# Attention by query chunk of both images in one turn, instead of image by image, in a vision-transformer block

**Trace summary.** How to read it: one execution, slowest core, us unless ns; L and a number is a source line. 1 busy time by engine, 2 the same in 40 slices (tenths; PEclk the granted TensorE clock), 3 DMA queues, 4 the chain that set the end, 5 groups by cost and what they waited for, 6 DMA issues and landing times.

```text
span 365.8 us, 4625 instructions; the slowest of 8 cores (357.6 to 365.8 us)
## 1 busy us (share of the span) xinstructions
PE 316.8 (87%) x1643; PEld 199.4 (55%) x1643; DVE 237.5 (65%) x477; ACT 173.3 (47%) x328; POOL 96.4 (26%) x106
## 2 busy tenths in 40 slices
PE   2999769999999999661779979997996998999996
PEld 1363426766776666521567455654554654665563
DVE  3337767888888888556797952772573767655552
ACT  1599725445444554123257024447667446434441
POOL 8001452555444445000520001121411121010210
PEclk9999989999999999975678955998989999899999
DMA  7996000000000000000000000000000000000000
GB/s 157 321 231 132 4 0 0 2 0 2 0 0 3 1 2 0 1 0 0 2 1 0 2 0 0 2 0 2 0 0 2 1 3 0 0 9 15 1 14 9
DMA packets 4438, 8.37 MB, mean 23 GB/s; under 512 B 2528, under 2 KB 3232, under 8 KB 4288
## 3 DMA queue, kind: packets, MB, share of 16 engines
q1 hardware_dynamic: 4416, 8.09, 9.2%
HBM read 7.68 MB, written 0.40 MB: 22 GB/s over the span
## 4 chain that ended last, share of the span: by engine, by line
PE 67%; DVE 19%; ACT 7%; DMA 2%; issue 2%; POOL 0%; SPq 0%; DVEq 0%; ACTq 0%
PE P L726 17%; PE P L1104 9%; PE P L775 6%; PE P L764 5%; DVE mx L1657 4%; PE P L1006 4%; PE P L1129 3%; PE P L1126 3%; PE P L963 3%; PE P L1019 3%; DMA x1f<-in_patches 2%; PE P L783 2%; PE P L712 2%; PE P L1117 1%; PE P L982 1%
## 5 line engine op out<-in xcount | busy, mean ns | idle before, releaser
L726 PE MATMUL P<-x1f,fw 128*128 128x512 f32 (+1 forms) x104 | 52.5, 590 | 3.8 <-DVE x1f L1462 1.9
L1657 DVE TENSOR_REDUCE mx<-P 112x1 f32<-112x336 f32 (+5 forms) x80 | 34.0, 479 | 12.9 <-PE P L966 9.4
L1380 ACT ACTIVATE su<-P 128x448 f32<-128x448 f32 (+3 forms) x48 | 23.8, 499 | 37.0 <-PE P L1104 34.7
L1104 PE MATMUL P<-xm,wmh 128*128 128x448 f32 (+3 forms) x96 | 36.0, 377 | 3.6 <-ACT su L1380 1.8
L1327 ACT ACTIVATE pt<-P 112x672 f32<-112x672 f32 (+3 forms) x44 | 26.2, 644 | 23.0 <-PE P L1006 22.8
L1769 DVE TENSOR_TENSOR hh<-su,P 128x448 f32<-128x448 f32 (+3 forms) x48 | 26.4, 561 | 11.8 <-ACT su L1380 10.2
L1104 PE MATMUL P<-xm,wml 128*128 128x448 f32 (+3 forms) x96 | 33.0, 346 | 0.0
L638 POOL TENSOR_SCALAR_AFFINE_SELECT pt<-pt 112x224 f32<-112x224 f32 x28 | 11.2, 407 | 77.9 <-ACT pt L1327 77.7
L963 PE MATMUL P<-kx,qx 128*112 128x336 f32 (+4 forms) x80 | 29.4, 416 | 2.0 <-DVE mx L1657 1.4
L579 POOL TENSOR_TENSOR prod<-t,si 128x512 f32<-128x512 f32 (+1 forms) x13 | 15.7, 1205 | 54.1 <-ACT t L1182 54.1
L1182 ACT ACTIVATE si<-P,fraw 128x512 f32<-128x512 f32 (+1 forms) x26 | 17.2, 663 | 21.5 <-PE P L726 21.5
(11 more groups left out here) (230 smaller groups left out, 643.2 us busy)
## 6 DMA issues: line engine op xcount, KB each, us to landing
x1f<-in_patches SPq DMA_DIRECT2D x2, 768.0 KB, 12.2
mraw<-in_w SPq DMA_DIRECT2D x2, 724.0 KB, 18.0
x1f<-in_patches SPq DMA_DIRECT2D x1, 832.0 KB, 13.9
con<-in_con SPq DMA_DIRECT2D x1, 823.0 KB, 15.4
rope<-in_rope SPq DMA_DIRECT2D x1, 588.0 KB, 16.1
x1f<-in_patches SPq DMA_DIRECT2D x1, 512.0 KB, 9.0
own<-in_own SPq DMA_DIRECT2D x1, 392.0 KB, 10.5
w<-in_w SPq DMA_DIRECT2D x1, 384.0 KB, 18.6
```

What stands on the lines that cost most here:

```text
L726: return mm(P[:, bank, 0:GROUP_W[g]], weights, moving, start=first, stop=last)
L1104: last = mm(P[0:m, b + n % 2, 0:width(c)], w[:, o:o + m], xm[j][:, tok_cols(c)], start=(w is wmh), stop=(w is wml))
L1380: nc.scalar.activation(su[0:r, n % 2, 0:w], P[0:r, 2 + n % 2, 0:w], ACT.Silu).then_inc(S["silu_done"], 1)
L1657: V.reduce_max(part, flat[0:TP, o:o + k1 - k0], axis=AX.X).then_inc(S["smax_read"], 1)
```

**Old kernel.**

- median of 3 runs: 365.44 us (364.61 to 366.55)
- profiled execution, slowest core: span 365.8 us (all cores: 357.6 to 365.8 us)
- mean granted TensorE clock, slowest core: 0.919
- PE busy: 316.8 us (87%)
- DVE busy: 237.5 us (65%)
- ACT busy: 173.3 us (47%)
- POOL busy: 96.4 us (26%)

**Computes.**

```python
h = _rmsnorm(x, ln1_w)
q, k, v = ...                                   # 4 query heads, 2 key-value heads, rotary on q and k
scores = jnp.einsum('bhtd,bhsd->bhts', q, k) / jnp.sqrt(jnp.float32(HD))
causal = jnp.tril(jnp.ones((Tx, Tx), dtype=bool))
scores = jnp.where(causal[None, None], scores, jnp.float32(-1e+30))
att = jax.nn.softmax(scores, axis=-1)
y = jnp.einsum('bhts,bhsd->bhtd', att, v).transpose(0, 2, 1, 3).reshape(Bx, Tx, Cx)
x = x + y @ wo.T
flat = _rmsnorm(x, ln2_w).reshape(-1, Cx)
probs = jax.nn.softmax(flat @ router_w.T, axis=-1)
```

**Modification.** The attention's stages take both images in one turn. `maxima` runs through 80 fills; the first 16 go round four banks, all later ones round two. `shift` is called once for each of the four chunks, as soon as that chunk's maxima are there; the transposes are done twice, to two sets of partitions, so that ScalarE writes the rows of heads 0 and 1 and VectorE those of heads 2 and 3. The pieces of `scores` go by chunk (4 pieces, then 7, for each image), and each chunk's sums are saved and inverted when it ends. The sums of `after` stay in the chunk's own bank.

The diff, cut to its core:

```diff
@@ -322,11 +323,9 @@
 
         def second_pass(recall, memory, prepare, maxima, shift, scores, after, route, spread, experts, finish):
 
-            in_turn(MEMORY_TURN, o=recall(), m=memory(0), n=memory(1), p=prepare(0), q=prepare(1), x=maxima(0))
-            in_turn(SCORE_TURN, u=shift(0), s=scores(0), x=maxima(1), t=shift(1))
-            in_turn(SCORE_TURN2, s=scores(1), a=after(0), r=route(0), w=spread(0))
-            in_turn(EXPERT_TURN, e=experts(0), a=after(1), r=route(1), v=spread(1))
-            in_turn(EXPERT_TURN2, e=experts(1), f=finish(0), g=finish(1))
+            in_turn(MEMORY_TURN, o=recall(), m=memory(0), n=memory(1), p=prepare(0), q=prepare(1))
+            in_turn(SECOND_TURN, x=maxima(), u=shift(), s=scores(), a=after(0), b=after(1), r=route(0), k=route(1),
+                    w=spread(0), v=spread(1), e=experts(0), g=experts(1), f=finish(0), h=finish(1))
 
 
         signals = {
...
@@ -479,9 +478,8 @@
         }
         SP = [{name: sem(f"{name}_{i}") for name in in_prepare} for i in range(OWN)]
 
-        RING = [[0, 1, 2, 3], [4, 5]]
+        WO_BANK = [7, 0]
         AFTER_BANK = [4, 0]
-        DEN_BANK = [4, 6]
 
         def qk_bank(i, c):
             return 4 * i + (0 if c else 2)
@@ -491,7 +489,7 @@
 
         OWN_FROM = 4
         OWN_BANK = [4 + (OWN_FROM + 2 + i) % 4 for i in range(OWN)]
-        SHIFT_BANK = [6, 4]
+        CHUNK_BANK = [6, 7]
         SPREAD_BANK = [4, 0]
         XT_BANK = B_GRAD
         QUERY_BANK = [B_Z1, B_KMV]
...
@@ -943,115 +942,116 @@
                            stop=True).then_inc(S[f"spread{c}_ps"], 1)
                     yield
 
-            def maxima(i):
+            def maxima():
 
 
                 pe.wait_ge(S["qx_zero"], 2 * OWN)
...
+                f = 0
+                for i in range(OWN):
+                    pe.wait_ge(SP[i]["rows0_ready"], 3)
+                    pe.wait_ge(SP[i]["rows1_ready"], 3)
+                    for qt in range(NT):
+                        for h in range(NH):
+                            for k0, k1 in key_chunks(qt):
+
+                                if f == FIRST_FILLS:
+                                    pe.wait_ge(SP[1]["rows0_ready"], 3)
+                                    pe.wait_ge(SP[1]["rows1_ready"], 3)
+                                if fill_again(f):
+                                    pe.wait_ge(S["smax_read"], fill_again(f))
+                                wide = max(k1 - k0, LEAST)
+                                diag = max(k0, qt * TP)
+                                o = fill_bank(f) * BANK - k0
+                                last = mm(flat[0:TP, o + k0:o + k0 + wide], qx[i][:, h, qt * TP:(qt + 1) * TP],
+                                          kx[i][:, h // 2, k0:k0 + wide], start=True, stop=diag >= k1)
+                                if diag < k1:
+                                    last = mm(flat[0:TP, o + diag:o + k1], idb[:],
+                                              maskb[:, diag - qt * TP:k1 - qt * TP], start=False, stop=True)
+                                last.then_inc(S["smax_ps"], 1)
+                                f += 1
+                                yield
+
+            def shift():
+
+                for i in range(OWN):
+                    for c, (t0, t1) in enumerate(CHUNKS):
+
+                        if c == 0:
+                            pe.wait_ge(S["smax_read"], FILLS * i + FIRST_FILLS)
+                        else:
+                            pe.wait_ge(S["max_ready"], i + 1)
+
+                        if i == 0:
+                            pe.wait_ge(S["recall_silu2"], 2)
+                            for k in range(2):
+                                pe.wait_ge(SP[1][f"rows{k}_ready"], 3)
+                        else:
+                            pe.wait_ge(S["den_log"], c + 1)
+                        if i and c:
+                            pe.wait_ge(S["wo_used"], 1)
+                        for t in range(t0, t1):
+                            for r in (64, 96):
+                                last = mm(P[r:r + 32, CHUNK_BANK[c], (t - t0) * TP:(t - t0 + 1) * TP], mx[i][:, t, :],
+                                          ident[0:TP, 0:TP], start=True, stop=True)
+                        last.then_inc(S["mxt_ps"], 1)
+                        yield
+
+            def scores():
 
                 def weights(n):
 
-                    kb, q0, q1 = PIECES[n]
+                    i, c, kb, q0, q1 = PIECES[n]
                     for hp in range(2):
                         m = 2 * n + hp
-                        if n == 0:
-
-                            pe.wait_ge(S["mrow_act"], 4 * i + 2 * hp + 2)
-                            pe.wait_ge(S["mrow_dve"], 4 * i + 2 * hp + 2)
+                        if first_of_chunk(n):
+
+                            pe.wait_ge(S[("mrow_act", "mrow_dve")[hp]], 2 * (2 * i + c) + 2)
 
                         if m >= 2:
-                            pe.wait_ge(S["exp_done"], 22 * i + m - 1)
+                            pe.wait_ge(S["exp_done"], m - 1)
                         for j in range(2):
                             first_q = min(q0, q1 - LEAST)
                             last = mm(P[0:TP, (m % 2) * 2 + j, 0:q1 - first_q], kx[i][:, hp, kb * TP:(kb + 1) * TP],
                                       qx[i][:, 2 * hp + j, first_q:q1], start=True, stop=True)
                         last.then_inc(S["st_ps"], 1)
 
-                def values(n):
-
-                    kb, q0, q1 = PIECES[n]
-
-                    pe.wait_ge(S["exp_done"], 22 * i + 2 * n + 2)
+                def values(n, diagonals):
+
+                    i, c, kb, q0, q1 = PIECES[n]
+
+                    pe.wait_ge(S["exp_done"], 2 * n + 2)
                     if q0 == kb * TP:
-                        pe.wait_ge(S["diag_done"], 14 * i + 2 * kb + 2)
-                    c = q0 >= 448
+                        pe.wait_ge(S["diag_done"], 2 * diagonals)
                     for h in range(NH):
-                        last = mm(P[32 * h:32 * h + 32, 6 + c, q0 - 448 * c:q1 - 448 * c], v1[i][:, kb, h // 2, :],
-                                  pt[0:TP, kb % 2, h, q0:q1], start=(kb == 0), stop=(kb == (6 if c else 3)))
+                        last = mm(P[32 * h:32 * h + 32, CHUNK_BANK[c], q0 - 448 * c:q1 - 448 * c], v1[i][:, kb, h // 2, :],
+                                  pt[0:TP, n % 2, h, q0:q1], start=(kb == 0), stop=last_of_chunk(n))
                     last.then_inc(S["pv_ps"], 1)
 
...
+                diagonals = 0
+                for n, (i, c, kb, q0, q1) in enumerate(PIECES):
+                    weights(n)
+                    if not first_of_chunk(n):
+                        values(n - 1, diagonals)
+                    diagonals += q0 == kb * TP
+                    yield
+                    if last_of_chunk(n):
+                        values(n, diagonals)
+                        yield
 
             def after(i):
 
-                b = AFTER_BANK[i]
-                if not i:
-                    pe.wait_ge(S["mrow_act"], 4 * OWN)
-                    pe.wait_ge(S["mrow_dve"], 4 * OWN)
-
-                pe.wait_ge(S["pv_saved"], 2 * i + 2)
                 for c in range(2):
-                    mm(P[:, DEN_BANK[i] + c, 0:width(c)], con[:, C_DEN:C_DEN + 128], pv[:, tok_cols(c)], start=True,
+
+                    pe.wait_ge(S["pv_saved"], 2 * i + c + 1)
+                    mm(P[:, CHUNK_BANK[c], 0:width(c)], con[:, C_DEN:C_DEN + 128], pv[:, tok_cols(c)], start=True,
                        stop=True).then_inc(S["den_ps"], 1)
-                yield
+                    yield
 
                 pe.wait_ge(S["yn_ready"], 2 * i + 2)
                 if i:
                     pe.wait_ge(S["wts_ready"], 2)
-                tiled(b, lambda t: yn[:, t * TP:(t + 1) * TP], wo[:], S["wo_ps"])
+                tiled(WO_BANK[i], lambda t: yn[:, t * TP:(t + 1) * TP], wo[:], S["wo_ps"])
                 yield
 
             def route(i):
@@ -1060,6 +1060,8 @@
 
 
                 pe.wait_ge(S["xd2_ready"], i + 1)
+                if not i:
+                    pe.wait_ge(S["smax_read"], FILLS * OWN)
                 transposes(turned(xd2), 128, b, S["xd2_ps"])
                 yield
...
@@ -1296,45 +1298,46 @@
                         spread_rows(act, copy, i, o, c)
                     yield
 
...
+            def maxima():
+                yield
+
+            def shift():
+
+                for n in range(2 * OWN):
+                    i, c = n // 2, n % 2
+
+                    act.wait_ge(S["mxt_ps"], n + 1)
+                    for h in range(2):
+                        nc.scalar.activation(qx[i][64:96, h, tok_cols(c)], P[64:96, CHUNK_BANK[c], 0:width(c)], ACT.Copy,
+                                             scale=con[64:96, C_MAXROW + h:C_MAXROW + h + 1]
+                                             ).then_inc(S["mrow_act"], 1)
+                    yield
+
+            def scores():
+
```

(166 more changed lines are left out.)

8 lines of the change are left out of this document (removed).

**Effect.** Run time went up by 3.8%.

The kernel with the change took 379.73 us (378.36 to 380.06, 4 runs), the kernel before, beside it, 365.83 us (364.61 to 366.55): 1.0379 times the time, with a 95% interval of 1.0347 to 1.0412. It is 13.9 us slower; 358.0 us had been forecast.

A forecast was written before the change was run, and what follows sets the result against it. No engine bounds it for long: VectorE paces lone maxima, TensorE awaits shift rows, then limits from 229 us. Attention terms (45 us for covered maxima and pieces the largest) sum to 74 us, 7.5 less than 81.7: 358.0 us, range 350.5 to 364.8.

The forecast's parts named there:

- work priced at the rate of the best stretch: Attention, 64 maxima beside scores: with 22 pieces priced from a 17.9 us stretch at 41 to 49 us, say 45.
- 12.5 us for the other matmuls, VectorE's waits and the last pieces: Attention: image 0's matmuls about 5 us, VectorE's in-order waits about 4.5 us, last seven pieces about 3 us, as estimates.
- the 3 us that it added for them: End of the attention: the last seven pieces, without maxima beside them, cost about 3 us, as an estimate.
- the 5 us for image 0's matmuls: TensorE's queue in the attention: image 0's normalisation, output projection and routing matmuls add about 5 us by estimate.
- The gain that was counted on: Start of the attention: only the first 16 maxima stay alone, 6.4 us, where image 0's 40 took 15.9 us.
- four shifts, transposes included: Attention's shifts: 56 transposes cost 5.3 us; four shifts replace two, each leaving about 1.2 us open (5 us).
- The stage behind: Expert stage behind the attention: claimed to be the same, as was the work ahead of 195 us.
- The rival that was named: Attention turn: lockstep lowers the clock, 40 us of TensorE work near 0.6, about 371 us; chance of slower 0.11.

**Why the prediction was wrong.**

**The main cause.** The kernel became 13.9 us slower because the same work stands in a worse order in the engines' in-order queues. With nothing but the order of the steps changed (half a piece of scores between the maxima instead of a whole one, image 1's divisions behind image 0's router, and image 0's divisions a step later on VectorE) the same kernel took 369.61 us instead of 379.73 us: 10.1 of the 13.9 us came back (by the ratios to the kernel before, 2.9 of 3.8 per cent). The first of these edits alone gave 371.97 us, the second alone 374.27 us, and the third alone 377.85 us, which can't be told from no change. Part of what came back is clock: compared at the same granted clock, the first edit shortens the attention by about 4 us; the second shortens the way from the last sums to the experts by 3.0 us on every core.

**The step that failed: work priced at the rate of the best stretch.** The forecast took the rate of a stretch in which TensorE was never idle, 28 maxima and 8 pieces of scores in 17.9 us, and priced the 64 maxima and 22 pieces that the change leaves at 45 us; with 12.5 us for the other matmuls, VectorE's waits and the last pieces it came to 57.5 us. On the slowest core this part took 71.3 us. That rate did not belong to the work but to its order: there, two fills followed each half piece, and VectorE read two banks while TensorE did the half piece. The change put three fills, or eight, in a row on two banks, and the chain of waits then alternates between a fill and a reduction of 0.46 to 0.58 us. Back in half pieces, with the same number of instructions, the two stretches that had three fills in a row became 1.8 and 2.0 us shorter at the same granted clock, and the one that had two became no shorter. The rate was also one at a granted clock of 1.00, which the four stretches of the kernel after did not have on that core (0.82, 0.84, 0.91 and 0.76).

**The pieces without maxima were priced at that rate too.** Of the 17.9 us of the well-filled stretch, 9.5 us were fills, so its 8 pieces cost 8.4 us, and seven pieces 7.4 us by the forecast's rate (an estimate); with the 3 us that it added for them it had 10.4 us, and a share of the 5 us for image 0's matmuls. The last seven pieces took 17.9 us, 2.6 us each, and putting the steps in a better order did not shorten them (20.3 us with their shift, before and after that edit). The kernel before had shown a nearer price: its eleven pieces of image 1, also without maxima and also beside image 0's normalisation and router, took 25.9 us, 2.4 us each.

**The gain that was counted on is not there.** Of the 16.1 us in which maxima ran alone before, the forecast took away 9.5 us, since only the first 16 stay alone. Those took 6.0 us, but the second chunk of an image has 24 maxima and the first chunk only four pieces of scores to hide them. Eight fills were left at the end of each of the two stretches that cover a second chunk, with no scores beside, and took 4.0 us (219.97 to 224.0) and 5.2 us (259.4 to 264.6). Alone ran 15.2 us in all: 0.9 us were won. This was to be read from the turn string and the counts per chunk before any run.

**The shifts were priced rightly, and that is why they give nothing.** The forecast put four shifts, transposes included, at 10.3 us. From the first transpose to the first score matmul they took 3.6, 2.4, 2.2 and 2.4 us on the slowest core, 10.6 in all; the two shifts before took 7.1 and 3.9 us, 11.0 in all. Twice the transposes and twice the shifts are therefore, by these traces, not what made the kernel slower. Doing the transposes once, for both engines to read, was not tried: ScalarE and VectorE would then read one PSUM bank on the same partitions at the same time.

**The stage behind was not the same.** The forecast had the work behind the attention unchanged. The expert stage itself was (86.7 us before, 86.8 us after, means over the cores), but the way to it grew from 2.1 to 5.7 us. VectorE waited 5.0 us at the division of the last chunk with the last steps of image 0's router behind it in its queue, and the experts need those weights. With the divisions put behind the router this way took 2.7 us.

**The rival that was named is half right.** The forecast's strongest way to a slower kernel was a lockstep of in-order engines in which the granted clock falls in each short gap. The lockstep is what happened. The clock is a second part, which varies from core to core: levels of 0.5 and 0.6 are there, as they were before (0.52 from 211.4 to 229.0 us). The stretch with two fills per piece took 17.4 us on cores at 1.00 and 18.9 us at 0.84, with the same program. When idle matmuls in two gaps of the reordered kernel raised the granted clock from 0.67-0.77 to 0.89-1.00 for 30 us, the time was 369.05 us against 369.61 us (1.0058 and 1.0085 times the kernel before, with intervals that overlap). From the first maximum to the end it was 2.2 us shorter in the mean of the cores and about 3 us on seven of them, but 173.1 us on the slowest, whose clock fell to 0.83 in a stretch ahead of the idle matmuls.

**What stays open.** The reordered kernel is still 0.85% (0.52 to 1.17%) slower than the kernel before. How much of that is clock stays open, since no run kept the clock up on all cores. That its end again runs through VectorE's division ahead of the router, and through the exponentials of seven pieces that have no maxima beside them, is read from its chain of waits; no run took these away.

**What to carry to other kernels.**

A rate read from a well-filled stretch holds only for the order that filled it: before pricing moved work with it, count in the new order how many writes of the producer follow one another per buffer, and which consumer's step stands ahead of the one that frees it. When two loops are to cover each other chunk by chunk, write down the amounts per chunk on both sides (here 24 maxima against four pieces, then 16 against seven); what has no partner runs alone, however well the totals match, and is priced from a stretch in which it ran alone. Before a shorter stretch is put down to an edit, compare it at the same granted clock, on another core if need be: 1.5 us that looked like order here were clock. A step that waits for another engine belongs behind everything in its queue that could already run, above all near the hand-over to the next stage. The Trainium skill, page "Perfetto Trace Analysis", section "Optimization Strategy", says that the same gap repeating on the engine that should be saturated can mean that there isn't enough SBUF or PSUM for the next tile; the trace here agrees as to the sign, a gap of 0.3 to 0.5 us on TensorE at each third fill on two banks, but the cure needed no further bank, only fewer fills in a row.

**What the runs showed of the hardware.**

A granted clock that was raised in one place did not shorten the kernel by what it gave there. With idle matmuls in two gaps the last chunk took 17.7 us at a granted clock of 1.00 on core 3, where it had taken 20.2 us at 0.74. But the clock falls in other places on other cores: in the same execution core 4 ran an earlier stretch at 0.83 in 18.5 us, which core 0 ran at 1.00 in 17.1 us under the same program, and core 4 was the slowest. Matmuls take about twice as long at the lower level: 12 transposes took 1.36 us at a granted clock of 0.50, which is 1.2 GHz (the kernel after, from 264.62 us), and 0.72 us at 1.00, which is 2.4 GHz (the kernel with half pieces, from 220.14 us).

ScalarE and VectorE read one PSUM bank at the same time from two sets of 32 partitions: in the kernel after their shift rows both start at 203.99 us, in 1.14 and 1.30 us.
